# New step tables, a hint on four loops' back edges, and zero rows written in pieces in a two-layer attention and expert kernel

## The chip, the cores and the metric

The kernel runs on one core of one Trainium2 chip. The metric is the device time of one execution in microseconds, the median of several runs; smaller is better.

## What is computed

32 sequences of 100 tokens with 256 features go through two layers. Each layer has an attention with 16 heads of 16 features over a context of 1444 rows, and then a feed-forward part. The second layer's query and output projections are rounded to 8-bit whole numbers; its feed-forward part sends each token to 3 of 12 experts.

```python
x = x + L0_xattn(layernorm(x), ctx)          # x: 32 x 100 x 256, ctx: 32 x 1444 x 256
x = x + L0_ffn(layernorm(x))                 # down(silu(gate(x)) * up(x)), weights looked up in a table of 16
x = x + L1_xattn(layernorm(x), ctx, mask)    # q and o: w8a8; the mask is all zeros
x = x + L1_ffn(layernorm(x))                 # top 3 of 12 experts, 256 -> 640 -> 256
```

## The kernel before

**Passes and slots.** The attention layers run as a pipeline over sequences, written out by hand for each engine. A pass `b` has two slots of G = 48 steps. In slot A (`slot_a`) the main job is layer 0 of sequence b and the side job prepares layer 1 of sequence b-1; in slot B the main job is layer 1 of sequence b-1 and the side job prepares layer 0 of sequence b+1. Each step does one pair of score tiles of the main job: PE computes the scores (L641), ACT takes the exponential (`probs`, L968), POOL the part that bf16 loses (`rest`, L1173), and PE multiplies by the values three steps later (L660, L662).

**Side job.** It makes K in 6 chunks and V in 6 (PE L681 and L686, ACT `high`, DVE `low`), placed by `CHUNKS`. K goes from `k_parts` to `khat` by 18 DMAs that SP issues (`load_khat`, L468).

**Maxima.** For every job PE computes 48 products of q and K (L708, `maxima`) into two banks in turn, and DVE reads each out with a maximum (L1324, `reduce_unit`); the third product in a row waits for the first one's reduction. The first ones of a job are done in its side slot, from step 17 on (`SIDE_AT`, when `khat` has come), the rest in the first 16 steps of its main slot (`MAIN_AT`). After 24 of them DVE folds (`FOLD_0` for the first half, `FOLD_1` for the second), PE turns (`TURN_0`, `TURN_1`), DVE splits one step later (`m_parts`, L1346), and SP issues two small DMAs into `qhat` (`load_max`, L476). The scores of step 0 wait for the first half's DMAs, those of step 24 for the second half's.

**Chains.** Beside it run the projections, norms and the feed-forward part of the sequence, at steps given by `PE_A`, `PE_B`, `ACT_A` and so on. Every engine does its instructions in the order of these tables; the engines meet in semaphores alone, so a step number is a place in an engine's order and not a time.

**Loop.** Passes 3 to 29 are one hardware loop on every engine (`Fori(FIRST, LAST_IT)`), the others are written out. The first passes also look up the weights of layer 0 on DVE and read all masks.

**Start.** In slot A of pass 0 SP issues one DMA of zeros over all 11040 rows of `xd_dram`, in which the last stage puts the routed tokens, and behind it the load of `x_res` (L503) and the maxima's DMAs. After the passes comes the expert stage, which waits for these zeros before it scatters.

Of the kernel before, what the change touches and what calls it, by code (L numbers as in the profile page):

```python
# [36 lines left out]
TP = KT * 128  # L37
# [10 lines left out]
SLOT_ROWS = 92 * 20 * 6  # L48
# [11 lines left out]
CHUNKS = ([0, 2, 4, 6, 8, 10, 13, 16, 19, 22, 25, 28], [0, 2, 4, 6, 8, 10, 13, 16, 19, 22, 25, 28])  # L60
MAIN_AT = ([i * 16 // 20 for i in range(20)], [i * 16 // 12 for i in range(12)])
SIDE_AT = ([17 + u * 22 // 24 for u in range(24)] + [39 + u * 9 // 4 for u in range(4)],
           [17 + u * 22 // 24 for u in range(24)] + [39 + u * 9 // 12 for u in range(12)])
FOLD_1, TURN_1 = (16, 16), (18, 18)
FOLD_0, TURN_0 = (39, 39), (42, 42)
SPLIT_AT = [22, 24, 28, 30, 34, 36]
PE_A = {"q0T": 5, "q0": 7, "q0N": 9, "o1T": 12, "wo1": 14}
PE_B = {"oT": 7, "wo": 9, "y1T": 15, "ffn0": 20, "ffn1": 22, "ffn2": 24, "down": 28, "q1T": 36, "q1": 37, "q1N": 44}
ACT_A = {"q0T": 6, "q0N": 10, "o1T": 13}
ACT_B = {"oT": 8, "y1T": 16, "ffn0": 21, "ffn1": 23, "ffn2": 25, "q1T": 37, "q1N": 45}  # L70
DVE_A = {"stats": 1, "var": 2, "apply": 4, "n0": 5, "n1": 6, "k0": 7, "q_nat": 8, "k1": 9, "k2": 10, "q_low": 11,
         "wo1": 15, "x3": 17}
DVE_B = {"n0": 4, "n1": 5, "x1": 10, "stats": 11, "var": 12, "apply": 14, "h0": 22, "h1": 24, "h2": 26, "x2": 29,
         "ln": 30, "apply2": 32, "k0": 33, "k1": 34, "k2": 35, "q_nat": 38, "q_low": 46}
POOL_AT = {"q0": 3, "ffn": 13, "q1": 31}
# [71 lines left out]
def program(nc, a, out, ctx, sem, sems):  # L147
# [244 lines left out]
    def _(sp):  # L392
# [85 lines left out]

        def slot_a(b):
# [5 lines left out]
            if isinstance(b, int) and b == 0:  # L485
                sp.wait_ge(const_ready, N_CONST)
                sp.dma_start(xd_dram.rearrange("(p a r) d -> p a (r d)", p=92, r=6),
                             mask_sb[0:92, :].bitcast(BF16).rearrange("p (u c) -> p u c", u=1).to_broadcast([92, 20, 2 * TP])
                             ).then_inc(out_sem, 16)
            if exists(side):  # L490
                if isinstance(side, int) and side == 0:
                    sp.wait_ge(out_sem, 16)
                sp.wait_ge(flag_ready, 1)
                flag = sp.value_load(mask_flag[0:1, 0:1], min_val=0, max_val=1)
                hold(sc_done[1], side * G)
                with sp.If(flag > 0):
                    sp.dma_start(mask_sb[:, 0:T], a["mask"][side]).then_inc(mask_ready, 16)
                with sp.Else():
                    sp.sem_inc(mask_ready, 16)
                load_khat(1, side)  # L500
            if exists(b):
                hold(dv["x1"], b)
                sp.dma_start(x_res[:, :], a["x"][b]).then_inc(x_res_in, 16)  # L503
# [100 lines left out]
        sp.wait_ge(out_sem, 96)  # L604
# [3 lines left out]
    def _(te):  # L608
# [227 lines left out]
        def layers(masked):  # L836

            for b in range(1, FIRST):
                slots(b, masked)
            with te.Fori(FIRST, LAST_IT) as b:  # L840
                slots(b, masked)
            for b in range(LAST_IT, B + 2):
                slots(b, masked)
# [111 lines left out]
    def _(ac):  # L955
# [139 lines left out]
        with ac.Fori(FIRST, LAST_IT) as b:  # L1095
            slot_a(b)
            slot_b(b)
# [53 lines left out]
    def _(po):  # L1151
# [53 lines left out]
        with po.Fori(FIRST, LAST_IT) as b:  # L1205
# [28 lines left out]
        po.wait_ge(out_sem, 16)  # L1234
# [28 lines left out]
    def _(ve):  # L1263
# [291 lines left out]
        with ve.Fori(FIRST, LAST_IT) as b:  # L1555
            slot_a(b)
            slot_b(b)
# [211 lines left out]
```

## Time and profile before

| | us |
|---|---|
| median of 3 runs | 5965.3 (5963.18 to 5971.62) |
| the profiled execution, its own time | 5966.75 |
| its span, first to last instruction | 5965.0 |
| PE busy in the span | 4602.2 (77%) |
| DVE busy | 3650.7 (61%) |
| POOL busy | 3128.6 (52%) |
| ACT busy | 2485.0 (42%) |
| mean granted clock of TensorE | 0.858 |

The span is that of the profiled execution; stages and passes are cut out of it by time. The start, up to the first score of pass 1, takes 417 us, the passes up to 4923 us, the expert stage the rest.

### The profile page before, as it was taken

Reading aid. Unit: us, or ns where it says so; the run is one execution under the profiler, and the core shown is the slowest. Engines: PE = TensorE matmul, PEld = TensorE weight load, DVE = VectorE, ACT = ScalarE, POOL = GpSimd, SP = SyncE. Lnnn points to the kernel's source line nnn. Section 1 sums busy time; section 2 is a strip of 40 time slices with the busy share of each in tenths; the row PEclk is TensorE's granted clock in tenths of the full one; section 3 lists DMA queues with packets and bytes.
Section 4 is the critical chain, followed back from the end, with each engine's and each line's share of the span. In section 5 each row is a group of like instructions: output and inputs, shape, how many; then the busy total and the mean of one; then the engine's idle time right before and its main releaser. Section 6 shows DMA issues by size and latency. Waiting matters only on the chain.

```text
span 5965.0 us, 148230 instructions
## 1 busy us (share of the span) xinstructions
PE 4602.2 (77%) x47997; PEld 3350.1 (56%) x48185; DVE 3650.7 (61%) x6751; ACT 2485.0 (42%) x5133; POOL 3128.6 (52%) x3450
## 2 busy tenths in 40 slices
PE   2268888888888888888888888888888876099993
PEld 1136666666666666666666666666666654066662
DVE  6757776667666676666666666666676756311113
ACT  0144544444444444444444444444444443122220
POOL 1226665666555565555555555555565655511115
PEclk8579998899898898888889888889898886599995
DMA  3363333333333333333333333333333322311113
GB/s 76 123 153 71 71 71 71 71 71 72 72 75 78 74 77 74 74 73 73 71 71 71 75 71 75 71 71 71 71 75 71 70 48 75 142 42 39 37 38 94
DMA packets 385130, 442.72 MB, mean 74 GB/s; under 512 B 103072, under 2 KB 358616, under 8 KB 380232
## 3 DMA queue, kind: packets, MB, share of 16 engines
q1 hardware_dynamic: 373608, 394.03, 29.8%
q10 hardware_dynamic: 3520, 18.48, 1.0%
q0 software_dynamic: 7200, 19.67, 1.0%
q8 instruction: 485, 7.95, 0.6%
q14 instruction: 317, 2.60, 0.2%
HBM read 177.39 MB, written 92.57 MB: 45 GB/s over the span
## 4 chain that ended last, share of the span: by engine, by line
POOL 29%; issue 28%; PE 23%; DVE 8%; SPq 5%; DMA 3%; POOLq 1%; ACT 1%; DVEq 0%; ACTq 0%
POOL rest L1173 26%; PE bank L911 6%; PE bank L925 3%; PE bank L708 3%; DVE mx L1324 3%; PE bank L686 2%; SPq L503 2%; PE bank L641 2%; SPq L468 2%; PE bank L681 1%; POOL xd_dram L1239 1%; PE bank L660 1%; POOL arena L1250 1%; PE bank L776 1%; DMA khat<-k_parts 1%
## 5 line engine op out<-in xcount | busy, mean ns | idle before, releaser
L1173 POOL TENSOR_TENSOR rest<-probs 128x400 bf16<-128x400 f32 x3072 | 2744.1, 907 | 2054.1 <-ACT probs L968 2051.3
L1324 DVE TENSOR_REDUCE mx<-bank 100x1 f32<-100x482 f32 (+1 forms) x3072 | 1939.2, 653 | 1312.1 <-PE bank L708 1301.8
L968 ACT ACTIVATE probs<-bank 128x400 f32<-128x400 f32 x3072 | 1537.0, 503 | 2384.1 <-PE bank L641 2328.2
L708 PE MATMUL bank<-khat,qhat 128*100 128x482 bf16 (+1 forms) x3072 | 1300.8, 434 | 578.2 <-DVE mx L1324 383.9
L641 PE MATMUL bank<-qhat,khat 128*128 128x200 bf16 x6144 | 1135.8, 270 | 177.2 <-issue 95.1
L660 PE MATMUL bank<-v_mem,probs 128*128 128x33 bf16 (+1 forms) x12288 | 1209.8, 184 | 43.9 <-POOL rest L1173 41.0
L662 PE MATMUL bank<-v_mem,rest 128*128 128x33 bf16 (+1 forms) x12288 | 1178.3, 179 | 0.0
L660 PEld LDWEIGHTS bank<-v_mem,probs 128*128 128x128 bf16 (+1 forms) x12288 | 976.1, 100 | 213.4 <-POOL rest L1173 82.9
L662 PEld LDWEIGHTS bank<-v_mem,rest 128*128 128x128 bf16 (+1 forms) x12288 | 878.1, 100 | 57.8 <-issue 6.5
L641 PEld LDWEIGHTS bank<-qhat,khat 128*128 128x128 bf16 x6144 | 619.3, 108 | 509.4 <-issue 248.2
L708 PEld LDWEIGHTS bank<-khat,qhat 128*100 128x100 bf16 x3072 | 390.2, 130 | 719.9 <-DVE mx L1324 502.1
L686 PE MATMUL bank<-wv,c_parts 128*128 128x256 bf16 x4608 | 672.3, 286 | 3.1 <-DVE k_parts L1352 3.1
L681 PE MATMUL bank<-c_parts,wk 128*128 128x512 bf16 x2116 | 615.4, 399 | 25.7 <-issue 6.6
L686 PEld LDWEIGHTS bank<-wv,c_parts 128*128 128x128 bf16 x4608 | 468.2, 104 | 92.7 <-issue 11.9
L1244 POOL TENSOR_TENSOR arena<-arena 128x640 bf16<-128x640 f32 x86 | 107.7, 1252 | 518.9 <-ACT arena L1138 518.9
L1138 ACT ACTIVATE arena<-bank,b1a 128x128 f32<-128x128 f32 x430 | 139.2, 364 | 563.0 <-PE bank L911 562.9
L911 PE MATMUL bank<-arena,w1a 128*128 128x128 bf16 x2580 | 356.7, 233 | 2.2
L1690 DVE COPY arena<-bank 128x256 f32<-128x256 f32 x86 | 36.5, 425 | 517.5 <-PE bank L925 517.5
L1352 DVE SCALAR_TENSOR_TENSOR k_parts<-bank,bk,k_parts 128x512 bf16<-128x512 f32 x384 | 285.2, 743 | 80.7 <-ACT k_parts L984 80.7
L681 PEld LDWEIGHTS bank<-c_parts,wk 128*128 128x128 bf16 x2304 | 237.5, 105 | 169.3 <-issue 36.6
L911 PEld LDWEIGHTS bank<-arena,w1a 128*128 x2580 | 243.7, 97 | 106.1 <-issue 7.1
L991 ACT ACTIVATE v_mem<-bank 128x512 bf16<-128x512 f32 x384 | 239.3, 623 | 125.0 <-PE bank L686 103.6
(242 smaller groups left out, 4148.9 us busy)
## 6 DMA issues: line engine op xcount, KB each, us to landing
khat<-k_parts SPq DMA_DIRECT2D x1152, 128.0 KB, 5.3
c_dram<-c_parts SPq DMA_DIRECT2D x32, 1536.0 KB, 6.6
c_parts<-c_dram SPq DMA_DIRECT2D x96, 512.0 KB, 4.1
ctx_t<-in_ctxT SPq DMA_DIRECT2D x32, 1444.0 KB, 6.0
v_mem<-in_mask ACTq DMA_DIRECT2D x32, 564.1 KB
arena<-in_w SPq DMA_DIRECT2D x24, 640.0 KB, 5.5
xd_dram<-mask_sb SPq DMA_DIRECT2D x1, 11040.0 KB
arena<-xd_dram SPq DMA_DIRECT2D x86, 128.0 KB, 2.1
```

The costliest lines, as they stand in the source:

```text
L641: last = te.matmul(o, khat[l][:, j, (t + n) * 128:(t + n + 1) * 128], qhat[l][:, j, :, :].rearrange("p s q -> p (s q)"), start=not masked, ...
L660: te.matmul(o, pb[0:r, 2 * c + 1:2 * c + 256:2], v, start=(t + n == 0 and s == 0), stop=False, skip_group_check=True)
L662: last = te.matmul(o, rest[0:r, g % 4, c:c + 128], v, start=False, stop=(t + n == KT - 1), skip_group_check=True)
L681: last = te.matmul(kv_bank[i % 2][:, :], wk[l][:, pw, k, s * 128:s * 128 + 128], c_parts[:, pc, k, c * 512:c * 512 + 512], start=(n == 0), ...
L686: last = te.matmul(kv_bank[i % 2][:, half * D:(half + 1) * D], c_parts[:, pc, k, t * 128:t * 128 + 128], wv[l][:, pw, k, :], start=(n == 0 ...
L708: te.matmul(o, qhat[l][:, j, s, :], khat[l][:, j, c * MC:c * MC + n], start=not masked, stop=True).then_inc(m_mm[l], 1)
L911: last = te.matmul(hid_at(t, i), w1a[:, n, pw, k * HID + i * 128:k * HID + i * 128 + 128], yTt[t % 2][:, (2 * py + k) * 128:(2 * py + k + ...
L968: nc.scalar.activation(probs[:, g % 4, 0:4 * S], sc_bank[g % 2][:, 0:4 * S], ACT.Exp).then_inc(exp_done[l], 1)
L991: nc.scalar.activation(vhat[l][:, t:t + 2, :, 0:HD], kv_bank[i % 2][:, :].rearrange("p (n h d) -> p n h d", n=2, h=H), ACT.Copy).then_inc( ...
L1173: po.tensor_tensor(rest[:, g % 4, 0:4 * S], probs[:, g % 4, 0:4 * S], hi, ALU.subtract).then_inc(res_done[l], 1)
L1324: ve.tensor_reduce(mx3[:, h, s * 4 + jj, c:c + 1], mx_bank[u % 2][0:S, 0:min(MC, T - c * MC)], AX.X, ALU.max).then_inc(m_red[l], 1)
L1352: ve.scalar_tensor_tensor(k_parts[:, s, 1, c * 512:c * 512 + 512], kv_bank[i % 2][:, :], bk[l][:, s:s + 1], k_parts[:, s, 0, c * 512:c * 5 ...
```

## The change

The tables of steps are replaced; the maxima are 17 + 32 in slot A (20 + 36 before) and 16 + 31 in slot B (12 + 28). Four loops (PE, ACT, POOL, DVE; not SP) are made with `hint_back_edge=True`, which puts a prefetch hint for the closing branch at the top of each iteration. The one DMA of zeros and SP's wait for it go; in slot A of passes 1 to 32 SP writes 345 rows of zeros from 3 partitions behind the K loads, 32 pieces in all, and POOL waits for all of them ahead of the scatter.

```diff
-SLOT_ROWS = 92 * 20 * 6
+ZERO_ROWS = 3 * (-(-CT * 128 // (3 * B)))
+SLOT_ROWS = ZERO_ROWS * B
...
-CHUNKS = ([0, 2, 4, 6, 8, 10, 13, 16, 19, 22, 25, 28], [0, 2, 4, 6, 8, 10, 13, 16, 19, 22, 25, 28])
-MAIN_AT = ([i * 16 // 20 for i in range(20)], [i * 16 // 12 for i in range(12)])
-SIDE_AT = ([17 + u * 22 // 24 for u in range(24)] + [39 + u * 9 // 4 for u in range(4)],
-           [17 + u * 22 // 24 for u in range(24)] + [39 + u * 9 // 12 for u in range(12)])
-FOLD_1, TURN_1 = (16, 16), (18, 18)
-FOLD_0, TURN_0 = (39, 39), (42, 42)
-SPLIT_AT = [22, 24, 28, 30, 34, 36]
-PE_A = {"q0T": 5, "q0": 7, "q0N": 9, "o1T": 12, "wo1": 14}
-PE_B = {"oT": 7, "wo": 9, "y1T": 15, "ffn0": 20, "ffn1": 22, "ffn2": 24, "down": 28, "q1T": 36, "q1": 37, "q1N": 44}
...
+CHUNKS = [[0, 1, 3, 5, 7, 10, 13, 16, 19, 23, 26, 30], [1, 2, 4, 5, 7, 8, 14, 15, 17, 22, 26, 32]]
+MAIN_AT = [[0, 0, 0, 0, 1, 3, 3, 4, 6, 6, 7, 9, 9, 11, 12, 12, 15], [0, 0, 2, 4, 5, 6, 7, 7, 10, 13, 13, 14, 14, 15, 15, 15]]
+SIDE_AT = [[17, 17, 18, 19, 20, 21, 22, 23, 25, 26, 26, 27, 27, 28, 29, 30, 31, 32, 34, 34, 35, 36, 37, 38, 39, 41, 42, 44,
+  46, 47, 47],
+ [17, 17, 18, 19, 20, 20, 22, 23, 24, 25, 26, 27, 28, 29, 30, 30, 31, 31, 33, 34, 35, 36, 37, 38, 39, 39, 40, 43,
+  44, 47, 47, 47]]
+FOLD_1 = [16, 15]
+TURN_1 = [17, 16]
+FOLD_0 = [39, 38]
+TURN_0 = [43, 41]
+SPLIT_AT = [20, 25, 28, 28, 36, 36]
+PE_A = {'q0T': 6, 'q0': 7, 'q0N': 10, 'o1T': 13, 'wo1': 14}
+PE_B = {'oT': 7, 'wo': 11, 'y1T': 15, 'ffn0': 20, 'ffn1': 22, 'ffn2': 25, 'down': 29, 'q1T': 37, 'q1': 38, 'q1N': 44}
...
```

In the tables of ACT and DVE most places move by one step or none (`ffn2`, `h1` and `var` of slot B one later); those of DVE that move further are `q_nat` in slot B (38 to 36) and `q_low` in slot B (46 to 42), and on POOL `ffn` goes from 13 to 11.

```diff
+        def zero_rows(b):
+
+            rows = xd_dram.rearrange("(b p r) d -> b p r d", b=B, p=3)[b]
+            zero = zeros3[:, :, :].rearrange("p j q -> p (j q)")[:, 0:2 * D].rearrange("p (u c) -> p u c", u=1)
+            sp.dma_start(rows, zero.to_broadcast([3, ZERO_ROWS // 3, 2 * D])).then_inc(out_sem, 16)
+
         def slot_a(b):
...
-            if isinstance(b, int) and b == 0:
-                sp.wait_ge(const_ready, N_CONST)
-                sp.dma_start(xd_dram.rearrange("(p a r) d -> p a (r d)", p=92, r=6),
-                             mask_sb[0:92, :].bitcast(BF16).rearrange("p (u c) -> p u c", u=1).to_broadcast([92, 20, 2 * TP])
-                             ).then_inc(out_sem, 16)
             if exists(side):
-                if isinstance(side, int) and side == 0:
-                    sp.wait_ge(out_sem, 16)
...
                 load_khat(1, side)
+                zero_rows(side)
...
-            with te.Fori(FIRST, LAST_IT) as b:
+            with nc.Fori(FIRST, LAST_IT, engines=[mybir.EngineType.PE], hint_back_edge=True) as b:
...
-        po.wait_ge(out_sem, 16)
+        po.wait_ge(out_sem, 16 * B)
```

## Rows read from the trace of the kernel before

**Rows 1.** Windows: us, then each engine's busy time, clock, DMA share, GB/s
```profile
core 0: us, PE busy (x) PEld busy (x) DVE busy (x) ACT busy (x) POOL busy (x), PEclk, DMA share, GB/s
...
162.00:292.00 130.00, 29.12 (x244) 18.34 (x242) 90.64 (x92) 24.04 (x43) 39.91 (x25) 0.50 0.34 135
...
417.00:4637.00 4220.00, 3524.53 (x39296) 2604.78 (x39468) 2937.49 (x5526) 2040.11 (x4145) 2518.26 (x2870) 0.90 0.35 73
```
**Rows 2.** Waits of PE from 782 to 4510: us in total, times, longest
```profile
PE bank L708 <- DVE mx L1324: 245.5, 325, 2.6
PE bank L708 <- DMA khat<-k_parts: 139.0, 34, 6.6
PE bank L641 <- issue: 91.0, 26, 4.1
```
**Rows 3.** PE's timeline, first scores of passes and first maxima of step 17
```profile
557.63 0.33 PE L641 MATMUL bank<-qhat,khat 128*128 128x200 bf16 x2 [0.93 <-DMA qhat<-m_parts]
...
586.75 0.53 PE L708 MATMUL bank<-khat,qhat 128*100 128x482 bf16 x1 [2.74 <-issue]
...
701.13 0.34 PE L641 MATMUL bank<-qhat,khat 128*128 128x200 bf16 x2 [0.84 <-DMA qhat<-m_parts]
...
729.02 0.61 PE L708 MATMUL bank<-khat,qhat 128*100 128x482 bf16 x2 [1.36 <-DMA khat<-k_parts]
...
843.71 0.51 PE L641 MATMUL bank<-qhat,khat 128*128 128x200 bf16 x2 [3.91 <-issue]
...
873.14 0.61 PE L708 MATMUL bank<-khat,qhat 128*100 128x482 bf16 x2 [0.34 <-DMA khat<-k_parts]
...
4493.26 0.51 PE L641 MATMUL bank<-qhat,khat 128*128 128x200 bf16 x2 [3.38 <-issue]
```
**Rows 4.** SP's timeline at the start: issue times
```profile
161.36 0.74 SPq L487 DMA_DIRECT2D xd_dram<-mask_sb  x1
162.15 110.89 SPq L503 DMA_DIRECT2D x_res<-in_x  x1
273.15 3.01 SPq L476 DMA_DIRECT2D qhat<-m_parts  x2
```
**Rows 5.** Timelines of DVE and PE at the start
```profile
239.83 0.20 DVE L1346 COPY m_parts<-bank 24x100 bf16<-24x100 bf16 x1
...
292.16 0.49 PE L641 MATMUL bank<-qhat,khat 128*128 128x200 bf16 x2 [56.70 <-DMA qhat<-m_parts]
...
293.81 0.86 DVE L1362 TENSOR_TENSOR c_parts<-ctx_t,c_parts 128x512 bf16<-128x512 f32 x1 [39.03 <-ACT c_parts L1002]
```
**Rows 6.** Window at the start, columns as in rows 1
```profile
245.00:285.00 40.00, 0.00 (x0) 0.00 (x0) 9.43 (x12) 0.00 (x0) 0.00 (x0) 0.50 0.26 108
```
**Rows 7.** SP's timeline in one pass of the loop
```profile
4518.45 0.38 SPq L503 DMA_DIRECT2D x_res<-in_x  x1
...
4526.94 28.62 SPq L476 DMA_DIRECT2D qhat<-m_parts  x4
...
4565.77 13.08 SPq L468 DMA_DIRECT2D khat<-k_parts  x18
```
**Rows 8.** PE's timeline: step 24 of slot A, step 17 of slot B
```profile
4530.47 0.34 PE L641 MATMUL bank<-qhat,khat 128*128 128x200 bf16 x2
...
4585.67 1.03 PE L708 MATMUL bank<-khat,qhat 128*100 128x482 bf16 x2 [5.64 <-DMA khat<-k_parts]
```
**Rows 9.** Waits of PE, first from 4520 to 4557, then from 4586 to 4638
```profile
PE bank L708 <- DVE mx L1324: 3.9, 7, 1.0
...
PE bank L708 <- DVE mx L1324: 5.7, 4, 2.6
```
**Rows 10.** DVE's timeline late in slot B
```profile
4617.41 1.23 DVE L1324 TENSOR_REDUCE mx<-bank 100x1 f32<-100x482 f32 x2
4618.55 2.92 DVE L1390 TENSOR_SCALAR y<-x,mv,rstd 100x256 f32<-100x256 f32 x1
```
**Rows 11.** Windows, columns as in rows 1
```profile
4489.30:4493.30 4.00, 0.62 (x12) 0.50 (x10) 0.41 (x2) 0.91 (x2) 2.06 (x3) 0.50 0.13 28
...
4620.00:4632.00 12.00, 8.38 (x80) 5.85 (x80) 9.20 (x19) 3.33 (x8) 5.79 (x8) 0.57 0.00 1
```

More of the change, by code:

```diff
@@ L68 @@
-PE_B = {"oT": 7, "wo": 9, "y1T": 15, "ffn0": 20, "ffn1": 22, "ffn2": 24, "down": 28, "q1T": 36, "q1": 37, "q1N": 44}
[L69 to L74, printed above, removed]
@@ L75 @@
-POOL_AT = {"q0": 3, "ffn": 13, "q1": 31}
+CHUNKS = [[0, 1, 3, 5, 7, 10, 13, 16, 19, 23, 26, 30], [1, 2, 4, 5, 7, 8, 14, 15, 17, 22, 26, 32]]
[4 more added lines that the diff above has]
+  44, 47, 47, 47]]
@@ new lines @@
+FOLD_1 = [16, 15]
[5 more added lines that the diff above has]
+PE_B = {'oT': 7, 'wo': 11, 'y1T': 15, 'ffn0': 20, 'ffn1': 22, 'ffn2': 25, 'down': 29, 'q1T': 37, 'q1': 38, 'q1N': 44}
+ACT_A = {'q0T': 7, 'q0N': 10, 'o1T': 13}
+ACT_B = {'oT': 9, 'y1T': 15, 'ffn0': 21, 'ffn1': 23, 'ffn2': 26, 'q1T': 37, 'q1N': 44}
+DVE_A = {'stats': 1,
+ 'var': 2,
+ 'apply': 3,
+ 'n0': 5,
+ 'n1': 6,
+ 'k0': 7,
+ 'q_nat': 8,
+ 'k1': 9,
+ 'k2': 10,
+ 'q_low': 11,
+ 'wo1': 14,
+ 'x3': 17}
@@ L78, in by_step @@
+DVE_B = {'n0': 4,
+ 'n1': 5,
+ 'x1': 10,
+ 'stats': 11,
+ 'var': 13,
+ 'apply': 14,
+ 'h0': 22,
+ 'h1': 25,
+ 'h2': 26,
+ 'x2': 29,
+ 'ln': 30,
+ 'apply2': 32,
+ 'k0': 33,
+ 'k1': 34,
+ 'k2': 35,
+ 'q_nat': 36,
+ 'q_low': 42}
+POOL_AT = {'q0': 3, 'ffn': 11, 'q1': 31}
 def by_step(steps):
@@ L603, in _ @@
             sp.dma_start(out_rows[:, 5 * c:5 * c + 5, :], acc[:, 5 * c:5 * c + 5, :]).then_inc(out_sem, 16)
-        sp.wait_ge(out_sem, 96)
+        sp.wait_ge(out_sem, 16 * B + 80)
     @block.tensor
@@ L1094, in _ @@
             slot_b(b)
-        with ac.Fori(FIRST, LAST_IT) as b:
+        with nc.Fori(FIRST, LAST_IT, engines=[mybir.EngineType.Activation], hint_back_edge=True) as b:
             slot_a(b)
@@ L1204, in _ @@
             slot((1, b - 1), chain_b, b)
-        with po.Fori(FIRST, LAST_IT) as b:
+        with nc.Fori(FIRST, LAST_IT, engines=[mybir.EngineType.Pool], hint_back_edge=True) as b:
             slot((0, b), chain_a, b)
@@ L1554, in _ @@
             slot_b(b)
-        with ve.Fori(FIRST, LAST_IT) as b:
+        with nc.Fori(FIRST, LAST_IT, engines=[mybir.EngineType.DVE], hint_back_edge=True) as b:
             slot_a(b)
```

## The prediction

> **What bounds the kernel now.** I read the windows first, to see which stage holds the time. The loop of passes from 417 to 4637 us is 4220 of the 5965 us [rows 1]; in it PE is busy for 84% (3524.53 of 4220.00) and DVE for 70%, and no engine is full. The 130 us ahead of that, from 162 to 292, hold only 29.12 us of PE work. So two things are to be explained: what PE waits for inside a pass, and what it waits for at the start.
>
> Second, the waits of PE inside the loop, over 26 periods [rows 2]: 245.5 us for maxima that DVE has not read out of the two banks (9.4 a pass), 139.0 us for K to be loaded (5.3 a pass), and 91.0 us in 26 pieces called "issue", in which nothing that the profile shows is waited for (3.5 a pass).
>
> Third, the starts of passes in PE's timeline. The "issue" pieces stand at the loop's back edge: 3.91 us before 843.71, 3.38 before 4493.26 [rows 3]. Between these two starts lie 25 passes: (4493.26 - 843.71) / 25 = 146.0 us each. Two passes begin without a back edge, at 557.63 and 701.13: they wait 0.93 and 0.84 us for a small DMA instead [rows 3].
>
> Fourth, the queue of SP at the start. The write of zeros is issued at 161.36, the next DMA is stuck in issue for 110.89 us, and the maxima behind it (which step 24 of the first real slot needs) go out at 273.15 [rows 4]. They had been ready on DVE since 239.83 + 0.20; PE stands 56.70 us until 292.16 [rows 5].
>
> **Part 1: the zero rows leave the start.** Without the big write SP issues the maxima at 240.0. Their issue took 3.01 us behind the full queue [rows 4]; I allow 2.8 for issue and landing together. PE would resume at 242.8 and not 292.16: 49.4 us. DVE has the look-ups to finish in that time, but it stood idle for 39.03 us before 293.81 [rows 5], so it is nearly done by then; at worst it is some 10 us late. The table also moves this split from step 19 to 18, worth one look-up (2 to 3 us). I take 48 us, with 38 and 54 as ends.
>
> The 32 pieces cost something instead. The big write is 92 x 20 x 6 rows of 1 KB, 11040 KB, in the 130 us from 161.4 to 291 (PE's release at 292.16 less a landing), 85 KB/us, so a piece of 345 rows takes 4.1 us at that rate, plus about 0.8 us of issue on SP. It stands behind the last K load of slot A, about 4518.5 in the pass shown, and is over by 4524; the next urgent DMA, the maxima of the second half, goes out at 4526.94 [rows 7], and PE's step 24 begins at 4530.47 [rows 8]. So it is covered, with 3 us to spare, and costs 0. The other bound: if it is paid by contiguous runs and not by bytes, the 345 runs of 1 KB in a piece against the big write's 92 x 20 = 1840 runs of 6 KB give 130 x 345 / 1840 = 24 us; it would end near 4543, 12.7 us after step 24 wants to start, which is 400 us over 32 passes. The K loads, whose runs are 1 KB too, move 18 x 128 KB in 13.08 us of issue [rows 7], 176 KB/us, so I stay near the lower end.
> A share of 0.26 of the DMA engines was busy from 245 to 285, while the zeros were nearly alone [rows 6]: about 4 of 16. By the Trainium skill (DMA: Bandwidth & Descriptors, "Why a DMA increments its semaphore by 16 and not by 1") a copy runs on the largest number up to 16 that divides the outer dimensions of both sides, which is 4 for 92 partitions, so rule and row agree. For a piece with 3 outermost the same rule gives 3 engines, and by it the piece takes 4.1 x 4 / 3 = 5.5 us and not 4.1: the rule speaks against this edit, but by 1.4 us that the same 3 us still cover.
>
> **Part 2: the hint on the back edges.** If the next instructions are there when PE branches, a looped pass starts as the two unrolled ones do. From a pass's first score to the first maximum of step 17 takes 29.1 us (557.63 to 586.75) and 27.9 (701.13 to 729.02) without an edge, 29.4 (843.71 to 873.14) after one [rows 3]. Add the wait ahead: 0.9 + 28.5 = 29.4 without, 3.5 + 29.4 = 32.9 with; the range of the four rows gives 2.8 to 4.1 for the difference, and I take 3.2. What is late next is K: in both passes without an edge PE waits again at step 17, 2.74 and 1.36 us, for a load which SP issues in one unbroken row; that is why the saving is not the whole 3.5 plus the slow clock behind the edge. 26 x 3.2 = 83 us. Bounds: 0 if the hint does nothing; 169 if each pass became like the one begun at 701.13 (up to PE's last work before 843.71 it took 138.67 us, with its own wait 139.5, against 146.0).
> The rows show a stall at a taken branch and none in straight code; the Trainium skill (Runtime: NRT & Kernel Launch, "Instruction fetch mechanics") has the same cause, a taken branch whose target page is not held is fetched first. By Advanced Engine Details and Errata, "Control Flow Timing", a compare-and-branch costs about 108 ns, and by that the edge itself would return 26 x 3.4 = 88 us.
>
> **Part 3: the tables.** Slot A goes from 56 maxima to 49, slot B from 40 to 47; 4 of A's 7 leave the steps from 17 on, and of B's 7, 4 go into steps 0 to 16. A maximum costs DVE about 0.6 us (two take 1.23) [rows 10].
> - Both heads (steps 0 to 16) are bound by SP's row of K loads: in slot B it is issued from 4565.77 for 13.08 us without a break [rows 7], and PE stands 5.64 us until 4585.67 [rows 8]. Four more maxima there only shorten this stall: 0. For the same reason the three that leave A's head give 0.
> - A's tail: PE waited 3.9 us for maxima there [rows 9], so four fewer give 4 x 0.6 = -2.4.
> - B's tail: 5.7 us of such waits [rows 9]. The longest stands behind DVE's 2.92 us scaling at 4618.55 [rows 10]; the new table puts the last V chunk at step 32, so that PE has 12 matmuls to do beside it: half of the longest wait of 2.6, -1.3. The two maxima together in step 28, behind the last gate product, are pulled apart: a third of the other 3.1, -1.0. Three more maxima there are 1.8 us of DVE, of which I take 1.1 as not hidden: +1.1.
> - The maxima that the next pass starts with are turned at step 41, not 42: the 0.9 us wait goes. -0.9.
> Sum -4.5 us a pass, for 31 passes -140. Ends: all of these waits gone and the clock held up in the 12 us where it was granted at 0.57 [rows 11], 3.9 + 5.7 + 5, is -15; a badly placed wait, priced below, +5.
>
> **Sum.** 5965 - 48 - 83 - 140 = 5694 us of span. The profiled execution took 5966.75 us with a span of 5965.0, and the median of the runs is 5965.3, so the same number serves for it. Less than 0.2% (12 us) either way can't be told from no change.
>
> **Rivals.**
> - The hint does nothing, or the other engines' edges take PE's place: ACT, DVE and POOL wait for PE at the edge now, and what their own edges cost is not seen. 5965 - 48 - 140 = 5777. Chance 0.12.
> - The tables give nothing, since one wait goes and the next engine holds: 5965 - 131 = 5834. For it: B's tail has slack that no table of maxima touches. Chance 0.13.
> - The tables give 10 us a pass, since shorter waits keep the clock up: from 4489.3 to 4493.3 it was 0.50, and 0.57 from 4620 to 4632 [rows 11]. 5965 - 131 - 310 = 5524. Chance 0.12.
> - Slower: DVE's query sum now stands at its step 36, ahead of PE's product at step 38. DVE waits there with the next maxima, the fold and the split behind it in order, and PE for their banks. If that costs 4.2 us a pass over today it eats all 131 us of parts 1 and 2; at +5 the time is 5965 - 131 + 155 = 5989. Against it: DVE idled in this place anyway. Chance 0.05.
> - The pieces of zeros are slow (a price per run, or few engines) and hold the maxima's DMA back: 5 us late at step 24 in each of 32 passes is 160, so 5854; at the upper bound of 400 us it would be slower than before. Chance 0.03, a small part of it slower.
> The forecast keeps 0.55. From 5580 to 5830 lie the forecast, the dead hint, and half of the two cases around: 0.8. Faster 0.93, same 0.02, slower 0.05.
>
> **What would show it.** Right: no "issue" before the first score of a looped pass; PE's step 24 of the first slot near 240; passes 138.3 us apart (146.0 - 3.2 - 4.5), with a K wait in both slots; no wait of SP behind the pieces. Wrong: "issue" still at 3.5 us; a new wait of PE for maxima at step 39 of slot B; scores at step 24 waiting for the maxima's DMA.

## The result, and the profile after

The kernel after takes 5835.25 us (median of 4 runs, 5831.51 to 5838.46) beside 5968.46 for the kernel before (4 runs): a ratio of 0.9771, 95% interval 0.9749 to 0.9793, or 137 us of 5965 saved (all differences below are such ratios times 5965). The forecast was 5694, so the direction was right, about half of the gain came, and the time lies above the range. (It is also the 5834 of the rival in which the tables give nothing. That is coincidence: below, the tables give the most.) The profiled execution took 5831.51 us with a span of 5829.8.

The order of reading is that of the prediction. First the windows; the columns are those of [rows 1], and the first stretch runs from the first score of pass 1 to that of pass 30 (4492.4, so its end is 0.6 us early), as 417 to 4637 does before.

```profile
386.30:4491.80 4105.50, 3492.18 (x39469) 2581.00 (x39469) 2999.11 (x5524) 2032.63 (x4145) 2480.93 (x2870) 0.91 0.39 77
```

The loop lost 114 us (4220 to 4105), and the start 30 us (417 to 386). What lies behind the loop grew by 10 us in the profiled executions (1328 to 1338). Then the waits of PE, 25 passes of the loop in each kernel (us in total, times, longest), of before and, in the second fence, of after:

```profile
PE bank L708 <- DVE mx L1324: 239.8, 321, 2.6
PE bank L708 <- DMA khat<-k_parts: 133.6, 33, 6.6
PE bank L641 <- issue: 87.7, 25, 4.1
```

```profile
PE bank L738 <- DVE mx L1354: 276.7, 391, 2.3
PE bank L671 <- DMA qhat<-m_parts: 163.3, 46, 7.8
PE bank L738 <- DMA khat<-k_parts: 44.1, 29, 2.7
PE bank L749 <- DVE q_int L1433: 26.3, 23, 1.2
PE bank L671 <- issue: 14.4, 25, 0.6
```

"Issue" fell from 3.5 to 0.6 us a pass: the hint does what it says. K's waits fell to a third. But a row that was not there before has come in second place: scores (L671) that wait for `qhat<-m_parts`, 163.3 us, or 6.5 a pass. It is the sign that the prediction put last. SP's and PE's timelines in pass 8 show how it comes about (start, duration, what; SP's times are times of issue):

```profile
1381.56 16.14 SPq L498 DMA_DIRECT2D khat<-k_parts  x18
1397.90 0.92 SPq L513 DMA_DIRECT2D xd_dram<-zeros  x1
1399.10 3.92 SPq L533 DMA_DIRECT2D x_res<-in_x  x1
1404.52 1.93 SPq L536 DMA_DIRECT2D x_dram<-x  x1
1406.80 4.72 SPq L506 DMA_DIRECT2D qhat<-m_parts  x2
```

```profile
1415.71 0.51 PE L671 MATMUL bank<-qhat,khat 128*128 128x200 bf16 x2 [6.54 <-DMA qhat<-m_parts]
```

The piece is issued in 0.9 us. The maxima's two small DMAs behind it are issued from 1406.80 on, take 4.72 us instead of 1.6 to be issued, and land 4 us later still. What the DMA engines did meanwhile is in the same profile's DMA view from 1397 to 1416, one value per half microsecond: the busy share of the 16 engines in tenths, and what they moved (1 GB/s is 1 KB/us).

```profile
DMA  9999988422111242211116211111111111101100
GB/s 175 140 149 168 116 112 132 99 45 41 24 26 26 60 134 47 37 28 26 24 30 144 41 26 26 15 39 50 36 26 26 27 27 26 24 19 47 34 1 0
```

Full until 1400, while the K loads drain; from 1401 to 1414 it is 1 to 2 tenths, that is two or three engines of 16, but for two short bursts near 1404 and 1407. These engines write the zeros, row by row, at about 26 KB/us, and the maxima's rows land only when that is over.

At the start PE resumes as forecast, and DVE does not keep up (PE, then DVE):

```profile
244.12 0.49 PE L671 MATMUL bank<-qhat,khat 128*128 128x200 bf16 x2 [2.02 <-DMA qhat<-m_parts]
```

```profile
245.81 2.02 DVE L1344 TENSOR_TENSOR down_w<-down_w,khat 128x1280 f32<-128x1280 f32 x1
247.86 1.36 DVE L1343 TENSOR_SCALAR khat<-khat,lut_h 128x1280 f32<-128x1280 int32 x1
```

The look-ups that DVE did alone before now run beside PE's, ACT's and POOL's work, and the two instructions of one take 2.02 and 1.36 us. In the kernel before, in the same place:

```profile
246.13 1.49 DVE L1314 TENSOR_TENSOR down_w<-down_w,khat 128x1280 f32<-128x1280 f32 x1
247.65 0.89 DVE L1313 TENSOR_SCALAR khat<-khat,lut_h 128x1280 f32<-128x1280 int32 x1
```

### The profile page after: what moved, and what is told of

Its sections match the earlier page's. It is cut to its first block, busy times and chain, and to the rows that moved or that the text cites. A ratio compares the mean times of both kernels' runs of the same rounds, so it can differ in the third digit from the quotient of the medians.

```text
span 5829.8 us, 148604 instructions
## 1 busy us (share of the span) xinstructions
PE 4578.6 (79%) x48185; PEld 3326.1 (57%) x48185; DVE 3719.2 (64%) x6751; ACT 2477.4 (42%) x5133; POOL 3099.7 (53%) x3450
## 4 chain that ended last, share of the span: by engine, by line
POOL 32%; issue 30%; PE 21%; DVE 9%; DMA 4%; SPq 2%; POOLq 1%; ACT 1%; DVEq 0%; ACTq 0%
POOL rest L1203 28%; PE bank L941 6%; PE bank L955 3%; DVE mx L1354 2%; PE bank L738 2%; PE bank L716 2%; DMA qhat<-m_parts 2%; PE bank L671 2%; POOL xd_dram L1269 1%; PE bank L711 1%; POOL arena L1280 1%; DMA khat<-k_parts 1%; PE bank L690 1%; POOLq L1201 1%; DVE khat L1343 1%
## 5 line engine op out<-in xcount | busy, mean ns | idle before, releaser
L1203 POOL TENSOR_TENSOR rest<-probs 128x400 bf16<-128x400 f32 x3072 | 2714.1, 900 | 1881.3 <-ACT probs L998 1870.1
L1354 DVE TENSOR_REDUCE mx<-bank 100x1 f32<-100x482 f32 (+1 forms) x3072 | 1911.0, 651 | 812.8 <-PE bank L738 801.9
L998 ACT ACTIVATE probs<-bank 128x400 f32<-128x400 f32 x3072 | 1519.5, 504 | 1991.3 <-PE bank L671 1940.1
L738 PE MATMUL bank<-khat,qhat 128*100 128x482 bf16 (+1 forms) x3072 | 1214.8, 420 | 520.0 <-DVE mx L1354 434.4
L671 PE MATMUL bank<-qhat,khat 128*128 128x200 bf16 x6144 | 1136.8, 271 | 233.5 <-DMA qhat<-m_parts 206.5
L671 PEld LDWEIGHTS bank<-qhat,khat 128*128 128x128 bf16 x6144 | 567.9, 105 | 525.5 <-DMA qhat<-m_parts 193.2
L738 PEld LDWEIGHTS bank<-khat,qhat 128*100 128x100 bf16 x3072 | 365.5, 128 | 704.2 <-DVE mx L1354 596.1
L716 PE MATMUL bank<-wv,c_parts 128*128 128x256 bf16 x4608 | 698.2, 293 | 1.7 <-DVE v_mem L1386 1.5
L711 PE MATMUL bank<-c_parts,wk 128*128 128x512 bf16 x2304 | 631.0, 385 | 21.6 <-DVE c_parts L1392 10.9
L716 PEld LDWEIGHTS bank<-wv,c_parts 128*128 128x128 bf16 x4608 | 481.6, 106 | 105.3 <-issue 11.8
L1386 DVE TENSOR_TENSOR v_mem<-bank,v_mem 128x512 bf16<-128x512 f32 x384 | 263.3, 686 | 65.6 <-ACT v_mem L1021 65.5
```

Of the source, the lines that this page charges most:

```text
L671: last = te.matmul(o, khat[l][:, j, (t + n) * 128:(t + n + 1) * 128], qhat[l][:, j, :, :].rearrange("p s q -> p (s q)"), start=not masked, ...
L711: last = te.matmul(kv_bank[i % 2][:, :], wk[l][:, pw, k, s * 128:s * 128 + 128], c_parts[:, pc, k, c * 512:c * 512 + 512], start=(n == 0), ...
L716: last = te.matmul(kv_bank[i % 2][:, half * D:(half + 1) * D], c_parts[:, pc, k, t * 128:t * 128 + 128], wv[l][:, pw, k, :], start=(n == 0 ...
L738: te.matmul(o, qhat[l][:, j, s, :], khat[l][:, j, c * MC:c * MC + n], start=not masked, stop=True).then_inc(m_mm[l], 1)
L998: nc.scalar.activation(probs[:, g % 4, 0:4 * S], sc_bank[g % 2][:, 0:4 * S], ACT.Exp).then_inc(exp_done[l], 1)
L1203: po.tensor_tensor(rest[:, g % 4, 0:4 * S], probs[:, g % 4, 0:4 * S], hi, ALU.subtract).then_inc(res_done[l], 1)
```

## The experiments

All ratios are to the kernel before on the same chip. Times per slot and per step are means over passes 4 to 28, read off the first scores of the steps in PE's timeline.

### Where the pieces' time goes: place, number of partitions, none

Five kernels share one question. The first puts the piece behind the maxima's DMAs:

```diff
                 load_khat(1, side)
-                zero_rows(side)
...
                 load_max(0, b, 1)
             if exists(side):
+                zero_rows(side)
                 load_max(1, side, 0)
```

> The kernel after, with the piece of zeros issued behind the maxima's DMAs of slot A's second half instead of ahead of them; nothing else differs. Theory (the piece, about 15 us from first to last packet, stands ahead of the maxima's rows and PE stands at step 24 of slot A for 4 to 8 us in each pass): that wait goes, a pass falls from 141.7 to 136 to 138 us, the time from 5835 to 5640 to 5700. Rival (the wait at step 24 only covers another one, and what is won there is lost again in slot B's head, where K is loaded): 5780 to 5835, with a K wait of 3 us or more back at step 17.

Measured: 5577.75, ratio 0.9324 (0.9304 to 0.9344), 267 us below the kernel after.

The second leaves it in its place, but reads and writes it by 15 partitions (345 = 15 x 23):

```diff
-    zeros3 = sb(p1, "zeros3", [3, NP, S], BF16)
+    zeros3 = sb(p1, "zeros3", [15, NP, S], BF16)
...
-            rows = xd_dram.rearrange("(b p r) d -> b p r d", b=B, p=3)[b]
+            rows = xd_dram.rearrange("(b p r) d -> b p r d", b=B, p=15)[b]
```

> The kernel after, with each piece read from 15 partitions (23 rows each) instead of 3 (115 rows each); it stays where it is, ahead of the maxima. Theory (the piece is slow because it runs on 3 rings, one row of 1 KB after the other): it takes 3 to 5 us, ends before step 24 wants its maxima, and the time is that of the kernel with the piece moved, 5640 to 5700. Rival (the price is one of the bytes or of the 345 descriptors in all, or the write collides with the K loads wherever it runs): the wait at step 24 stays above 3 us and the time within 30 us of 5835.

Measured: 5569.48, ratio 0.932 (0.9296 to 0.9344), 269 us below the kernel after. The same pass 8, SP and then the DMA view from 1337.5 to 1356.5:

```profile
1338.57 1.09 SPq L513 DMA_DIRECT2D xd_dram<-zeros  x1
1339.94 0.35 SPq L533 DMA_DIRECT2D x_res<-in_x  x1
1345.84 0.34 SPq L536 DMA_DIRECT2D x_dram<-x  x1
1347.10 1.61 SPq L506 DMA_DIRECT2D qhat<-m_parts  x2
```

```profile
DMA  9999999999887641000430000000000000100000
...
xd_dram<-zeros SPq DMA_DIRECT2D x1, 345.0 KB, 6.0
```

The engines stay full until the zeros have landed, 6.0 us after their issue, and are idle when the maxima come. Same bytes, same 345 rows of 1 KB: the price is neither per byte nor per row in all. It is that the rows come from few partitions.

The third is the dose, with 5 partitions (69 rows each):

> The kernel after, each piece read from 5 partitions (69 rows each) instead of 3 (115) or 15 (23): the dose. Theory (one row of 1 KB after the other on as many rings as there are partitions, some 0.13 us a row): a piece takes 15 x 69 / 115 = 9 us instead of 15, the maxima land 6 us earlier, the wait at step 24 falls from 6 to 1 us or less, the time to 5570 to 5630. Rival (the split by partitions makes no difference in between): over 5700.

Measured: 5710.12, ratio 0.956 (0.9541 to 0.9579). Above the kernel with 15 partitions that is 143 us, where 3 partitions cost 269. PE's wait for the maxima in slot A is 2.7 us a pass, against 6.1: the direction and order hold, but the expected 1 us and 5570 to 5630 do not. The DMA view from 1370 to 1390, with the piece issued at 1370.53, shows what the theory had wrong:

```profile
GB/s 162 119 129 127 139 154 143 162 94 80 61 47 49 29 57 25 25 47 125 25 25 25 25 25 25 25 16 78 92 14 0 0 0 33 0 0 0 0 0 0
```

Once the K loads are through, the zeros move at 25 KB/us, the rate of the 3 partitions, and not at five thirds of it. More engines had a part and the rate stayed, so "one row after the other on each partition's engine" is not what sets it; 345 rows at this rate are 13.8 us. With 15 partitions the piece lands in 6.0 us, at least 57 KB/us.

The fourth has the one big write at the start and no pieces, with tables and hint as in the kernel after:

> The kernel after, with the one big write of zeros back in slot A of pass 0 and no pieces: the tables and the hint without the third part. Theory (the pieces cost 4 to 6 us in each pass and won 30 at the start): no wait at step 24, passes of 136 to 138 us, the start 30 us longer again, 5670 to 5730. Rival (the tables themselves put the wait at step 24): passes of 141 us and 5860 to 5870.

Measured: 5612.6, ratio 0.9392 (0.9369 to 0.9415), below the range of either theory. Pass 1 starts at 419.6 instead of 386.3, the passes are 133.5 us long. So pieces that don't hold the maxima return 43 us against the big write (5612.6 to 5569.48), 37 of them ahead of pass 1 (419.6 to 382.2), and the tables give more than was thought. In the steps of slot A the cost of the 3 partitions is in one place: from step 23 to 24 it takes 7.5 us in the kernel after, 4.2 with 5 partitions, and 1.3 in this one and in the first two.

The fifth asks what the pieces alone do to the kernel before:

> The kernel before with nothing but the third part: pieces of zeros in the passes from 3 partitions, no big write at the start. Theory (the piece takes 15 us and holds the maxima's rows; step 24 of slot A wants them at 37 us behind the slot's first score, 3 us later than with the new tables, and K is loaded as late as there): 48 us won at the start, 32 x 3 to 6 us lost in the passes, so 6010 to 6110, slower than before. Rival (the cost shows only beside the new tables): 5917, by the start alone.

Measured: 6148.67, ratio 1.0299 (1.0278 to 1.032): 178 us slower, more than expected. Pass 1 starts 37 us earlier, but step 23 to 24 takes 7.0 us instead of 1.3, and a pass 152.8 us instead of 146.0. So the pieces cost as much without the new tables, and the 3 us of cover that the prediction counted were no cover.

### The hint, with the new tables and with the old

```diff
-            with nc.Fori(FIRST, LAST_IT, engines=[mybir.EngineType.PE], hint_back_edge=True) as b:
+            with te.Fori(FIRST, LAST_IT) as b:
```

> The kernel after without the hint on the four loops. Theory (the hint is worth 3.2 us in each of 26 looped passes, as forecast): 5835 + 83 = 5918, and pieces of 3.5 us called issue are back ahead of each looped pass. Rival (in the kernel after the wait at step 24 stands at a fixed distance from the K loads and swallows what PE loses at the edge): the pieces of issue are back, the waits at step 24 are 3 us shorter, and the time stays below 5870.

Measured: 5922.07, ratio 0.9904 (0.9882 to 0.9925). In the kernel after the hint is worth 79 us by the ratios (87 by the medians), 3.45 a pass. The forecast was 83.

> The kernel before with nothing but the hint on the four loops. Forecast: 26 x 3.2 = 83 us less, 5882 against 5965, pieces of issue below 1 us. Rival (in the old order of steps the K loads are late next and take it back): less than 40 us.

Measured: 5956.74, ratio 0.9959 (0.9947 to 0.9971): 24 us, and not 83, although "issue" is gone here too. SP's timeline says why; before, then with the hint, pass 20, whose first scores stand at 3181.64 and 3166.66:

```profile
3178.97 2.00 SPq L452 DMA_DIRECT2D qhat<-q_parts  x3
...
3188.24 4.14 SPq L468 DMA_DIRECT2D khat<-k_parts  x6
```

```profile
3166.28 2.76 SPq L452 DMA_DIRECT2D qhat<-q_parts  x3
...
3173.57 0.40 SPq L429 DMA_DIRECT2D ctx_t<-in_ctxT  x1
3175.61 4.68 SPq L468 DMA_DIRECT2D khat<-k_parts  x7
```

In both, 9.3 us lie between the first query part and the first K load: ten DMAs in a row, and a flag read by SP. Before, this row began 2.7 us ahead of the slot's first score, under PE's stall at the edge. With the stall gone it begins at the score, and the first K load comes 9.1 us behind it and no longer 6.9. The side job's first maximum comes 20.4 to 22 us behind the first K load in each kernel whose slot waits for K, so PE gets at step 17 much of what it was spared at the edge: K's waits rise from 133.6 to 197.3 us in 25 passes.

Two edits move that first K load, each in the kernel with the hint alone and in the one with the pieces from 15 partitions. The first was meant to shorten the row, by issuing the context's two loads ahead of the query parts:

```diff
+            if exists(prep):
+                load_ctx(prep)
             if exists(side):
                 load_qhat(1, side)
-            if exists(prep):
-                load_ctx(prep)
```

> The kernel before with the hint, and in slot A the two loads of the context issued ahead of the query parts instead of behind them. Theory (with the hint alone the saved 3.5 us are lost again because the first K load of slot A stands at the end of a row of ten DMA issues on SP that starts with the query's low part; it moved from 6.9 to 9.1 us behind the slot's first score): the row is 1.3 us shorter, the first K load at 7.8, and the time 25 to 40 us below the kernel with the hint alone (5939, ratio to before 0.9959). Rival (the K wait comes from the transfers themselves, not from SP's row): same within 10 us.

> The kernel with the pieces from 15 partitions, with the same exchange on SP. Theory: first K load of slot A from 7.0 to 5.8 us behind the slot's first score, where DVE's first low part (ready at 6.0) takes over; K wait of slot A (1.2 us) mostly gone, 15 to 35 us less than 5569. Rival (slot A's head is DVE's): same within 10 us.

Measured: 5976.61 and 5598.6, ratios 1.0001 (0.9989 to 1.0014) and 0.9367 (0.9348 to 0.9386), slower than their bases by 25 and 28 us. The edit failed: the row got longer, in pass 20 of the first kernel 11.0 us from its first DMA (3172.88) to the first K load (3183.84) and no longer 9.3. The first K load moved to 9.8 from 9.1, and to 8.4 from 7.0, and a pass grew by 1.0 and 1.5 us. That is against both expectations, but the K load and the pass still move together. The second edit takes the context's loads out of slot A and issues them in the slot B ahead of it:

```diff
                 load_max(1, main, 1)
+            if exists(b + 2):
+                load_ctx(b + 2)
```

> The kernel before with the hint; the two loads of the context leave slot A and are issued in the slot B ahead of it, behind the maxima's DMAs. Exchanging them with the query parts had made SP's row longer (first K load of slot A 9.8 us behind the first score instead of 9.1) and each pass 1.0 us longer. Theory (slot A's head ends 21 us behind the first K load): the row is 1.3 us shorter, the first K load at 7.8, a pass 1.3 us shorter than with the hint alone, 5900 to 5920 against 5941. Rival (the exchange was slow because the context's transfer ran beside the query's and the K's): first K load earlier, no gain, 5941 within 10 us.

> The same move in the kernel with the pieces from 15 partitions. Theory: first K load of slot A from 7.0 to 6.0 us, where DVE's first low part takes over, a pass 0.5 to 1.0 us shorter, 15 to 30 us less (5530 to 5550 against 5560). Rival: nothing, within 10 us.

Measured: 5919.64, ratio 0.9899 (0.9883 to 0.9916), 36 us below the hint alone, with the first K load at 7.8 and a pass 1.4 us shorter; and 5558.21, ratio 0.929 (0.9273 to 0.9306), with the first K load at 6.4, 18 us below the 15 partitions by the middles, though the intervals overlap: a pass is 0.2 us shorter there and pass 1 starts 8 us later (390.1). So with the old tables the row on SP is where the hint's gain went. The same edit also takes the context's transfers out of this stretch, and the two are not told apart; with the new tables the gain is not shown.

The last one has the hint on PE's loop only:

> The kernel with the pieces from 15 partitions, with the hint on PE's loop alone; ACT, POOL and DVE without it. Theory (they reach their back edges while PE still has work queued, or fetch in the shadow of what PE does): 5560, within 12 us of the kernel with all four. Rival (an engine's own edge takes PE's place, as one rival of the forecast had it): a wait of PE for ACT, POOL or DVE in steps 0 to 3 of slot A, and 25 to 85 us more.

Measured: 5610.1, ratio 0.9392 (0.9374 to 0.9409), 43 us above the same kernel with four hints. The rival was right. DVE's timeline behind the edge, with PE's hint alone and then with four:

```profile
2939.37 2.51 DVE L1354 TENSOR_REDUCE mx<-bank 100x1 f32<-100x482 f32 x4 [2.72 <-issue]
```

```profile
2912.60 2.38 DVE L1354 TENSOR_REDUCE mx<-bank 100x1 f32<-100x482 f32 x4 [0.73 <-PE bank L738]
```

Step 0 to step 1 of slot A takes 5.7 us and not 3.0: PE has four maxima in step 0, and with the third it waits for DVE, which stands at its own edge.

### Which table gave what

Three groups of tables were put into, or left out of, kernels with the hint: the maxima (`MAIN_AT`, `SIDE_AT`, `FOLD`, `TURN`), the chunks (`CHUNKS`), and the chains (`PE_A` to `POOL_AT`, `SPLIT_AT`). Each kernel keeps the big write at the start, so none has pieces.

> The kernel before with the hint and the new tables of the maxima alone (MAIN_AT, SIDE_AT, FOLD and TURN); chunks and chains stay where they were. Theory (the maxima are what the forecast priced, and the rest of the tables' gain comes from the chunks and chains): 4 to 5 us a pass below the kernel with the hint alone, 120 to 150 us. Rival (the maxima's tables carry the whole 9 us): 270 us below it. Second rival (without the chunks moved, four more maxima in slot B's head lengthen it): under 60 us.

> The kernel before with the hint and new CHUNKS alone; maxima and chains are the old ones. Theory (the chunks are the large part: one V half-chunk's worth of work leaves slot B's tail for the head, where PE waited 5 us for K, and the chunk beside the down product goes where DVE has time): 120 to 200 us below the kernel with the hint alone (5941), K wait of slot B's head down from 5.6 to below 3 us. Rival (chunks and maxima only work together; each alone gives next to nothing, as the maxima alone did): under 50 us below it.

> Hint, new tables of maxima and new CHUNKS, but the old steps of projections, norms and feed-forward (PE_A to POOL_AT, SPLIT_AT), and the one big write of zeros at the start: the kernel with the big write, less the moved chains. Theory (six V matmuls that leave step 19 of slot B and fill the K wait in its head, and the chunk that leaves step 28, are worth 3 to 4 us a pass): 90 to 130 us below the kernel with the maxima alone, and within 60 us of the one with the whole tables. Rival (the chains, with down at step 29 and q_nat at 36, carry the rest): within 40 us of the kernel with the maxima alone.

> The whole new tables and the hint with the one big write, but the old CHUNKS: the same question from the other side. Theory: 90 to 130 us slower than the kernel with the whole tables (5613), with the K wait back in slot B's head (5 us in place of 0.3) and a wait of some 2 us at step 28. Rival: under 40 us slower.

| tables (all with the hint) | median | ratio | saved against before |
|---|---|---|---|
| old | 5956.74 | 0.9959 | 24 |
| new maxima | 5946.39 | 0.994 (0.9923 to 0.9957) | 36 |
| new chunks | 5778.0 | 0.9651 (0.9635 to 0.9667) | 208 |
| new maxima and chunks | 5730.68 | 0.9593 (0.9565 to 0.962) | 243 |
| new maxima and chains, old chunks | 5912.94 | 0.9895 (0.9866 to 0.9924) | 63 |
| all new | 5612.6 | 0.9392 (0.9369 to 0.9415) | 363 |

The maxima alone give 11 us where 120 to 150 were expected, and the intervals overlap. The chunks alone give 184, within the 120 to 200 expected. Put beside the maxima they give 207, and taken out of the whole they cost 300, both more than the 90 to 130 expected. The chains give 120 on top of maxima and chunks (60 at most were expected), but only 27 beside the old chunks: the parts do not add. What the chunks do is seen in slot B around the down product (L725 and L726), PE's timeline with old chunks and then with new ones (the hint alone, then the hint with the new chunks):

```profile
3285.86 0.41 PE L708 MATMUL bank<-khat,qhat 128*100 128x482 bf16 x1 [1.95 <-DVE mx L1324]
3286.10 1.39 PE L686 MATMUL bank<-wv,c_parts 128*128 128x256 bf16 x6
3287.28 3.90 PE L725 MATMUL bank<-down_w,hbuf 128*100 128x256 f32 x12
3291.20 0.82 PE L686 MATMUL bank<-wv,c_parts 128*128 128x256 bf16 x6
```

```profile
3182.16 2.75 PE L726 MATMUL bank<-down_w,hbuf 128*100 128x256 f32 x12
```

With the old chunks DVE has a low part of V and the gate's product between maxima, PE waits 1.95 us for one of these, and the work behind the wait runs slow: the same six V matmuls take 1.39 us and then 0.82, the down product 3.90 and not 2.75. The granted clock was 0.66 from 3286 to 3291. From the first scores of step 28 to those of step 30 it takes 8.6 us. In the other kernel V's chunk is at step 32, no wait stands there, the clock is 1.00, and it takes 4.1: 4.5 of the 5.5 us by which a pass got shorter (145.3 to 139.8).

What the chunks do not do is fill PE's wait for K in slot B, as two of the expectations had it. With the new chunks alone that wait stays at 5.0 us a pass (5.6 with the hint alone). It is gone in the kernel with the new maxima alone, and in the one with the old chunks and all else new, where 5 us were expected back. In both, four more maxima stand ahead of it, and the head of the first of them is 1.3 us longer and not 5 shorter. So the end of this wait was worth little.

The granted clock rises over 25 passes in sum (0.90 before, then new chunks, then all new with 15 partitions):

```profile
843.00:4493.00 3650.00, 3043.97 (x33900) 2249.61 (x34050) 2534.92 (x4775) 1759.88 (x3575) 2171.55 (x2475) 0.90 0.35 73
```

```profile
827.00:4322.00 3495.00, 2988.09 (x33875) 2214.07 (x34050) 2577.57 (x4775) 1752.57 (x3575) 2194.03 (x2476) 0.93 0.38 75
```

```profile
779.00:4102.00 3323.00, 2937.62 (x33876) 2196.69 (x34051) 2584.73 (x4778) 1748.70 (x3575) 2161.33 (x2477) 0.94 0.41 82
```

From the first to the third PE's busy time falls by 106 us for the same matmuls, and its idle time by 221 (606 to 385). About a third of the gain is PE working at the higher clock.

### The start, and a version that takes it all

`khat` is cleared by a MEMSET of 10.3 us behind the look-ups, ahead of K's first low part. This kernel puts it behind step 14 of DVE's chain:

```diff
-            if n == LOOKUPS - 1:
-                ve.memset(khat[1][:, :, :], 1.0).then_inc(lut_done, 1)
...
                 norm_apply(x1, "ffn", b).then_inc(dv["y1"], 1)
+                if isinstance(b, int) and b == 0:
+                    ve.memset(khat[1][:, :, :], 1.0).then_inc(lut_done, 1)
```

> The kernel with the pieces from 15 partitions, and the 10.3 us MEMSET of khat in DVE's row of slot B of pass 0 put behind step 14 of the chain, where DVE stood idle for 11 us, instead of ahead of the first low part of K. Theory (at the start DVE is the bound since PE is released at 240): pass 1 starts 8 to 10 us earlier (382 to 373), 5550. Rival (the K loads of this slot are held elsewhere, DVE idles 11 us later anyway): same within 5 us.

Measured: 5564.71, ratio 0.9301 (0.9285 to 0.9316), pass 1 at 378.5 instead of 382.2. The rival (same within 5 us) held: K's first low part comes 10 us earlier, but the third and later ones wait for ACT, so 4 us are left of it, and the intervals of the two ratios overlap.

> Everything that gave something, together: pieces from 15 partitions, the context's loads in slot B (from pass 1 on; moved already in pass 0 they made pass 1 start 8 us later), the MEMSET late in slot B of pass 0. Theory (the gains add): pass 1 starts near 378, passes of 132.5, 5540 against 5560. Rival (they are worth nothing together): 5560 within 10 us.

Measured: 5548.33, ratio 0.9282 (0.9266 to 0.9298): the best of all, 428 us below the kernel before and 292 below the one after. Over 15 partitions alone the middles differ by 23 us, with intervals that just touch; pass 1 started at 382.8 in its profile, so the MEMSET's part did not show again. Nearly all of the 292 is the one edit of the pieces.

## Why the prediction was wrong, step by step

Its four terms, and what the kernels above make of them:

| step | forecast | measured | from |
|---|---|---|---|
| start | -48 | -43, of them 37 ahead of pass 1 | big write against 15 partitions |
| hint | -83 | -24 in the old tables, -79 in the kernel after | with and without |
| tables | -140 | -339 beside the hint's 24 | big write against hint alone |
| pieces | 0 | +269 | 3 partitions against 15 |
| sum | -271 | -137 | |

**The pieces: "So it is covered, with 3 us to spare, and costs 0."** This step failed, and it decides the result. The mechanism was on record as a rival, "The pieces of zeros are slow (a price per run, or few engines) and hold the maxima's DMA back", at 5 us a pass and a chance of 0.03. Measured are 6.5 us of wait a pass (6.1 of them at step 24), and 8.8 us with what follows (141.7 against 132.9 us a pass); in the 5.3 us behind the wait shown above the granted clock was 0.50, and 1.00 in the same place with 15 partitions. Two things in the step were wrong. The price: 4.1 us were taken from a write that went over 92 partitions in runs of 6 KB, 85 KB/us, and the piece from 3 partitions moves at about 26; it kept its engines from about 1399 to 1414, 15 us, between the stated ends of 4.1 and 24. Neither end has the mechanism: it is not bytes, and it is not the number of 1 KB runs, which the piece from 15 partitions has too. And the check against SP's queue alone: SP was free again after 0.9 us, but the maxima's rows, issued from 1406.80 on, land only when the piece is through.
By the Trainium skill (DMA: Bandwidth & Descriptors, "Why a DMA increments its semaphore by 16 and not by 1") three outermost indices mean three engines, and the DMA view's 1 to 2 tenths agree. The prediction had cited this and scaled 4 engines to 3, from 4.1 us to 5.5. The number of engines alone does not give the price: with 5 partitions the rate was the same 25 KB/us. By the Trainium skill (Advanced Engine Details and Errata, "Clock Domains") an unobstructed 1 KB descriptor takes 42 to 43 ns, which would be an estimate of 4.9 us for 115 rows; the trace shows 15 us, so here the measurement decides.

**The hint: 3.2 us a pass.** Right in mechanism and size for the kernel after (3.45). It was priced on the rows of before, and there it would have been wrong: 0.7 a pass (146.0 to 145.3), 24 us in all. The prediction saw that K is late next, but charged it 0.3 to 0.4 us. It took the two passes without an edge as a model; what differed in these was not looked at, the row of SP that begins with the query's low part. The new chains put DVE's low part at step 42 instead of 46: the first K load comes at 7.0 us with them and at 8.9 in the kernel that keeps the old chains and has all else new, so part of what is booked under "tables" is the hint being let through. The rival that other engines' edges could take PE's place was right as a mechanism: three hints besides PE's are worth 43 us.

**The tables: -4.5 us a pass.** Mis-sized by a factor of 2.4 (140 against 339), and for the wrong reason. Slot A's tail was right: -2.4 forecast, and from step 18 to the slot's end -2.4 (34.5 to 32.1 us) in the kernel with the big write. Slot B's tail was forecast at -2.1 and gave -9.0 between steps 18 and 47 (48.8 to 39.8). The maxima, which were counted one by one, give 11 us alone. The chunks, of which the prediction said only "half of the longest wait of 2.6", are worth 184 us alone, most of it between steps 28 and 30: a wait for maxima that goes, the V matmuls that leave this place, and the clock behind the wait. The step "Four more maxima there only shorten this stall: 0" was near: the K wait of slot B goes and its head gets 1.2 us longer (29.4 to 30.6).

**The start: 48.** PE resumed at 244.12, forecast 242.8. From there to pass 1 it took 142 us and not 125; DVE ends its look-ups late, and the MEMSET comes 45.7 us after PE's release and not 29.5. The step "at worst it is some 10 us late" was 16. That this lateness is all of the 17 us is not shown: with the MEMSET moved, pass 1 came only 4 us earlier. Between the kernels with the big write and with 15 partitions it is 43 us in all; the tables themselves start pass 0 some 8 us later (170.06 against 161.56), as more of layer 0's first maxima stand in the last steps ahead of it, beside the look-ups.

**The signs.** Right: little "issue" ahead of a looped pass (0.6), and step 24 of the first slot near 240 (244). Wrong: passes of 138.3 (141.7), the K wait of slot B, which is nearly gone (0.1 us a pass, 5.2 before) instead of shorter, and "no wait of SP behind the pieces": the maxima's issue took 4.72 us. Two of the bad signs were seen. The last, scores at step 24 waiting for the maxima's DMA, is the one that cost. The new wait of PE for maxima at step 39 of slot B is there too, 1.2 us in each of the 25 passes and none before; it is far from the 4.2 us of its rival. In pass 8:

```profile
1507.59 0.64 PE L738 MATMUL bank<-khat,qhat 128*100 128x482 bf16 x1 [1.15 <-DVE mx L1354]
```

What stays open: how the gain of the chunks divides between the wait, the clock and the moved matmuls; why they are worth 184 us in one kernel and 300 in another; and what holds the zeros to 25 KB/us from 3 partitions and from 5.

## What to carry to other kernels

A DMA that nobody waits for is not free when it stands on the same queue as one that is urgent: price it by the rate from as few partitions as it has, not by that of a wide write, and follow its transfers to their landing, not only the issuing engine's time. When a stall at one engine goes, ask which row of another engine ran in its shadow; the hint gave 24 or 79 us by that alone. And in a schedule, look for the step where a wait of the bound engine has much of its work right behind it: there the wait and the slower clock behind it are both paid. Here the new chunks, which clear such a step, gave 184 us, and the new maxima, whose waits had been counted one by one, gave 11.

## What the runs showed of the hardware

- A taken back edge cost PE 3.5 us and DVE at least 2.7, both shown as "issue"; with the hint on the loop PE's is 0.6.
- 345 rows of 1 KB took about 15 us from 3 partitions, and landed 6.0 us after their issue from 15. With the K loads through, they moved at 24 to 27 KB/us from 3 partitions and at 25 from 5.
- A DMA's issue on SP takes 0.3 to 0.9 us and grows when the engines behind it are backed up: the two maxima's DMAs took 4.72 us to be issued behind the piece on 3 partitions and 1.61 behind that on 15.
- The same DVE look-up took 1.49 us while POOL was idle [rows 6] and 2.02 beside it. By the Trainium skill (Advanced Engine Details and Errata, "GPSIMD Details") POOL shares a read and a write interface with DVE and conflicts with DVE instructions in a 2-port perf mode or with two inputs in SBUF; this one has two. The trace fits that and does not single it out: PE and ACT were at work too, and the other instruction of the pair, a tensor-scalar, also went from 0.89 to 1.36 us.
- Behind a wait of 1.95 us six V matmuls took 1.39 us, and the next six of the same kind 0.82; the granted clock was 0.66 over the down product between them.
